# Order of VectorE's low parts, selections and scaling, and of ScalarE's copies around the pair of groups 6 and 7, and one more warming matmul

**Profiler page.** The page is one execution under the profiler, slowest core; times in us unless marked ns, Lnnn a source line. Parts: engine busy times, 40 slices in busy tenths (PEclk is TensorE's granted clock), DMA queues, the critical chain, the costliest instruction groups (busy, mean ns, idle before and its releaser), DMA issues.

```text
span 189.6 us, 2681 instructions
## 1 busy us (share of the span) xinstructions
PE 183.6 (97%) x922; PEld 154.4 (81%) x922; DVE 143.0 (75%) x193; ACT 94.7 (50%) x149; POOL 70.1 (37%) x111
## 2 busy tenths in 40 slices
PE   7999999999999999999999889999999999999994
PEld 3588887888887888886888668889999999999994
DVE  0799987997998968978879845667686777777743
ACT  2555076395276944153380536506565656565600
POOL 6002877000000078920000006515586666676700
PEclk9999999999999999999999999999999999999999
DMA  6997996000000000000000035525878888788534
GB/s 179 284 361 259 425 425 252 0 2 0 3 2 0 0 2 3 0 0 0 0 0 3 6 49 207 140 55 153 277 278 271 289 268 280 277 289 254 202 122 155
DMA packets 14813, 27.35 MB, mean 144 GB/s; under 512 B 2608, under 2 KB 5072, under 8 KB 13904
## 3 DMA queue, kind: packets, MB, share of 16 engines
q1 hardware_dynamic: 14128, 26.66, 41.4%
q10 hardware_dynamic: 672, 0.52, 1.0%
HBM read 18.71 MB, written 8.47 MB: 143 GB/s over the span
## 4 chain that ended last, share of the span: by engine, by line
PE 83%; DVE 10%; ACT 3%; issue 2%; DVEq 0%; ACTq 0%
PE k_ps L799 13%; PE y_ps L714 7%; PE y_ps L715 7%; PE y_ps L716 7%; PE k_ps L781 6%; PE k_ps L783 5%; PE k_ps L782 5%; DVE low_sel L1022 3%; PE k_ps L800 3%; PE low_ps L708 2%; PE low_ps L709 2%; PE low_ps L710 2%; PE y_ps L721 2%; DVE phase L1042 2%; PE y_ps L730 2%; PE y_ps L734 2%
## 5 line engine op out<-in xcount | busy, mean ns | idle before, releaser
L504 POOL TENSOR_TENSOR t_lo<-w_raw,t_hi 128x512 fp32r<-128x512 f32 x32 | 41.2, 1290 | 32.1 <-ACT t_hi L573 32.1
L1094 DVE COPY_PREDICATED x_all<-len_mask,k_ps 128x512 f32<-128x512 int32 x31 | 23.3, 753 | 15.9 <-PE k_ps L783 15.9
L567 ACT CAST xs_hi<-x_all 128x512 fp32r<-128x512 f32 x32 | 19.9, 622 | 25.8 <-PE k_ps L783 25.8
L714 PE MATMUL y_ps<-x_hi,w_hi 128*128 128x512 f32 x72 | 28.2, 392 | 0.0
L715 PE MATMUL y_ps<-x_hi,w_lo 128*128 128x512 f32 x72 | 28.1, 390 | 0.0
L716 PE MATMUL y_ps<-x_lo,w_hi 128*128 128x512 f32 x72 | 28.1, 390 | 0.0
L1022 DVE COPY_PREDICATED low_sel<-lab_mask,low_ps 32x512 f32<-32x512 int32 x32 | 23.4, 733 | 1.7 <-DVE mag L1063 0.2
L1034 DVE TENSOR_TENSOR xs_lo<-x_all,xs_hi 128x512 fp32r<-128x512 f32 x32 | 23.3, 732 | 0.0
L781 PE MATMUL k_ps<-xs_hi,t_hi 128*128 128x384 f32 (+1 forms) x68 | 22.3, 327 | 0.0
L573 ACT CAST t_hi<-w_raw 128x512 fp32r<-128x512 f32 x32 | 19.7, 616 | 4.0 <-DMA w_raw<-k_pad 4.0
L782 PE MATMUL k_ps<-xs_hi,t_lo 128*128 128x384 f32 (+1 forms) x68 | 20.8, 306 | 0.0
(11 more groups left out here) (218 smaller groups left out, 402.3 us busy)
## 6 DMA issues: line engine op xcount, KB each, us to landing
w_raw<-k_pad SPq DMA_DIRECT2D x32, 256.0 KB, 4.2
out<-x_all SPq DMA_DIRECT2D x31, 256.0 KB, 3.4
x_all<-in_xt SPq DMA_DIRECT2D x7, 1024.0 KB, 11.8
w_raw<-in_wt SPq DMA_DIRECT2D x3, 256.0 KB, 4.5
x_all<-in_xt SPq DMA_DIRECT2D x3, 256.0 KB, 3.9
a_raw<-in_a_lab SPq DMA_DIRECT2D x1, 320.0 KB, 4.3
w_raw<-in_wt ACTq DMA_DIRECT2D x1, 256.0 KB, 3.2
x_all<-in_xt ACTq DMA_DIRECT2D x1, 256.0 KB, 4.3
```

The lines of the kernel that those rows point to most:

```text
L504: g.tensor_tensor(t_lo[:, k % TR, :], t_raw[:, k % RAW, ::-1], f32(t_hi[:, k % TR, :]), ALU.subtract).then_inc(t_lo_done, 1)
L567: s.copy(xs_hi[:, h % XR, :], x_all[:, h, :]).then_inc(xs_hi_done, 1)
L714: mm(o, w_hi[:, c, cols(d)], moving(x_hi, g, c), start=(c == 0), stop=False, skip_group_check=True)
L1094: v.copy_predicated(x_all[:, h, :], mask, y2_ps[h % 2]).then_inc(o_done, 1)
```

**Timings so far.**

- time, median of 3 runs: 191.73 us (191.28 to 191.76)
- the profiled execution's own time: 191.29 us
- its span, first to last instruction: 189.6 us
- TensorE busy: 183.6 us, 97%
- VectorE busy: 143.0 us, 75%
- ScalarE busy: 94.7 us, 50%
- GpSimd busy: 70.1 us, 37%
- granted clock of TensorE in all 40 slices: 9 (90% or more)

**Task.**

```python
# layer 0: a linear map plus a low-rank term whose A depends on the sample's label
base  = einsum('bsi,oi->bso', x, W)
low   = einsum('bsi,bir->bsr', x, lora_A[label])      # 5 labels, rank 32
x     = x + base + einsum('bsr,or->bso', low, lora_B) * 0.5
# layer 1: a state-space convolution over the 512 positions, one kernel K per head
dt, A = exp(log_dt), -exp(log_A_real) + 1j * A_imag
Ct    = C * (exp(A*dt) - 1) / A
K     = 2 * einsum('hn,hnl->hl', Ct, exp(A*dt * arange(512))).real
y     = irfft(rfft(x, 1024) * rfft(K, 1024))[..., :512] + x * D
x     = x + y * (arange(512) < length[b])
```

**Patch.** Three things move and one is added. VectorE's low parts T3 and T2 go from ahead of group 5's selections to behind the scaling k_scale; its low part number 3 of the weights' sums goes from ahead of group 7's selections to behind its stack. On ScalarE the copy of K goes ahead of group 6's stack, and group 7's stack goes between the two copies of M1. WARM is 7 and not 6.

```diff
-WARM = 6
+WARM = 7
 # ScalarE, the pair
+                copy_k()
                 stack_low(g)
-                copy_k()
                 ...
                 for d in range(2):
                     act.wait_ge(m_done, m_at(i, "M1", d + 1))
                     s.copy(x_all[:, heads_a, cols(2 + d)], alpha[d]...).then_inc(alpha_read, 1)
-                stack_low(g + 1)
+                    if d == 0:
+                        stack_low(g + 1)
 # VectorE, groups 4 and 5
                 if g == DVE_KGEN + 1:
                     for name in sum_order:
                         sum_x(0, name)
+                if g == FIRST - 1:
+                    k_scale()
                     split_op_lo(0, "T3")
                     split_op_lo(0, "T2")
-                if g == FIRST - 1:
-                    k_scale()
                     k_factors_lo()
                     length_mask()
 # VectorE, the pair
                 select_low(g)
+                select_low(g + 1)
                 if i == 0:
                     split_s_lo(3)
-                select_low(g + 1)
```

**Estimate beforehand.** TensorE, busy almost end to end, was taken as the bound, with three mendable stalls of about 2.4 us. The moves' -1.75 and the seventh matmul's +0.21 gave -1.54 us, 190.2 from the median; range 189.5 to 190.9.

**Effect.** Run time went down by 1.1%.

The changed kernel takes 190.03 us (median of 6 runs, 189.27 to 190.37), the one before 191.66 (6 runs, 191.28 to 192.18); the ratio is 0.9889, with an interval of 0.9855 to 0.9922. The profiled execution has a span of 188.5 us for 189.6, and its own time is 190.22. The forecast was 190.2.

The account below looks back on a forecast made before the run.

Parts of the forecast that it names:

- step (5): At the start: one more warming matmul delays the first fold and costs 0.21 us, with bounds 0 and 0.42.
- (1) T3 and T2: On VectorE: group 5's selections start 1.23 us earlier, the 0.57 us stall goes, 0.38 us is left at group 6's selections.
- (2) K's copy: On ScalarE: M1's stall for K's copy goes, 0.91 us, and ScalarE is free for group 6's stack by 0.2 us.
- (3) The stacks: Group 7's stack comes at 108.89, L860 at 109.72 and not 111.47; a third stall of some 0.6 us remains.
- The sum of the moves: At L860, without the seventh matmul: 1.75 us gained, 109.72 for 111.47.
- (4) What comes late next: Behind L860: M7 has 0.65 us in hand, Toeplitz loads begin about 1 us earlier, and nothing is lost.
- signs of being wrong: M7 waiting for VectorE, group 6's selections behind 101, first chunk 0.4 or more later, or pass 2 waiting at its start.
- extra wait: Rival: TensorE stops ahead of M7 or K's copy delays group 6's stack, 0.3 to 0.9 us lost; 190.5 to 191.1, chance 0.12.
- that rival: K's copy and VectorE's selections slow each other, 2 us lost on the chain; 191.7, chance 0.07.
- The slower case: At the start: the first chunk's twelve matmuls run at the low clock, costing 2.3 us; 192.5, chance 0.05.
- The lower case: At the start: longer warming levels the 0.45 us between the runs; 189.7, chance 0.14.

Follow-up runs that it names:

- mask_warm7: The changed kernel with the length mask moved from ahead of T4's low part to behind the two sums with M6, seven warming matmuls: 189.87 us.
- warm7_only: The kernel before with seven warming matmuls for six and nothing else changed: 191.93 us, ratio 0.9986.
- split_only: The kernel before with only T3's and T2's low parts moved behind the scaling, six warming matmuls: 191.47 us, ratio 0.9961.
- both_warm4: The changed kernel with the length mask behind the sums with M6, K's copy behind group 6's stack again, and four warming matmuls: 190.59 us.

**Why the prediction was right.**

The time came out at 190.03 for 190.2, and the moves by the mechanism told. That the two lie so close is in part luck, by step (5). By its steps:

- **(1) T3 and T2.** Right: group 5's selections start as their sums end (84.29, sums to 83.86 + 0.39 = 84.25), the wait at L721 is gone, and nobody waited for T3's low part. Mis-sized: from the sums' end to group 6's selections it had been put at 100.59 - 83.47 = 17.12 us, and it is 16.92. The low parts start 0.08 before the scaling has ended (93.55 for 92.94 + 0.69) and lead on to fac_lo in 2.27 us, where 2.40 had been taken from an instance that went over into selections.
- **(2) K's copy.** Right: no wait at M1, and ScalarE free 0.18 us ahead of group 6's stack where 0.2 had been worked out. mask_warm7 then showed how thin that was.
- **(3) The stacks.** Right in kind: M1's second copy behind the stack, L861 0.83 us behind it, and a third wait left, 0.50 us for "some 0.6". Mis-sized: the selections of group 7 follow the stack of group 6 by 0.81 us and not 0.72, since they wait for that stack and s_lo(3) hadn't.
- **The sum of the moves** had been 1.75 us; 1.84 to 1.87 are measured. The two errors, 0.20 more and 0.09 less, make up the difference.
- **(4) What comes late next.** Right: the sums with M6 run at 111.02, M7 begins at 112.35 with no wait, 1.94 behind L861 as before (1.93), and pass 2 doesn't wait. The first load of Toeplitz rows, counted from the last low sum, comes 1.09 us earlier than before (111.09 less 83.86, for 111.40 less 83.08), where about 1 had been worked out.
- **(5) The seventh matmul.** The term of 0.21 us is what failed, though the total survived it. (The difference of the ends, 6.31 less 6.08, is 0.23; what was taken is the middle of 0 and 0.42.) The step took the fold's first end from one profile and held the clock's rise fixed. In the changed kernel's profile the fold is taken up 0.75 us later (6.87 for 6.12), since the second passes ran at the low level; over the profiles the last low sum is 0.12 us later than with six; and in the runs of warm7_only nothing is to be seen. The mark set for it, a first fold's end at 6.3, was missed, and pass 2 began at 124.81 and not at 124.3. One of the prediction's own signs of being wrong came up in this profile: the first chunk began 0.76 us later (7.88 for 7.12), and 0.4 had been the limit. The profiled execution fell by 1.07 us where the sum says 1.54. The median fell by 1.63, which is 1.84 less 0.21; but the four pairs with and without the seventh matmul put its price anywhere from -0.07 to 0.56, so that this closes is luck and no support for the term.
- **The rivals.** No extra wait arose ahead of M7. Group 6's selections took 3.05 us for 3.04 though K's copy ran beside their last third, so that rival fell. The slower case, with the first chunk at the low level, was priced at 2.3 us and given 0.05; the mechanism is real, but it was seen with six and four matmuls (split_only, both_warm4) and in none of the four profiles with seven. In split_only the last low sum is 1.86 us later than before's, for the 2.3 priced. The lower case, levelling the start, has its half in the narrower spread.

**What to carry to other kernels.**

Price a stall not by itself but by the chain that ends last behind it: three stalls priced at 2.4 us gave 1.84, one alone handed back 0.41 at the next, and only the edit on the engine that was last added in full. When an order is changed on one engine, go over the order on its partner again: K's copy first was worth 0.66 us, and harmful by 0.35 once VectorE had been relieved. Where the start varies from run to run, read the gain between two events behind it, and don't take the effect of the start from one profile.

**What the runs showed of the hardware.**

- TensorE's clock rose anywhere between about 4.0 and over 8 us in kernels whose first 3.7 us are the same. The last low sum of group 5, which also hangs on the loads of x, lay over 1.9 us with six warming matmuls (eight profiles) and over 0.2 us with seven (four).
- A VectorE instruction can start before the one ahead of it has ended: T3's low part by 0.08 us (93.55 for 92.94 + 0.69), and two low parts of 1.22 us each and the step to fac_lo took 2.27. That it needs nothing of the one ahead isn't enough: w_lo needs nothing of the stack, and started 0.04 us behind its end (110.30 for 109.58 + 0.68). What decides was not tested. Group 7's selections, which wait for group 6's stack, started 0.13 us behind its end (105.79 for 104.98 + 0.68).
- ScalarE's copy of 128x1024 out of PSUM (103.06 to 104.08) beside the last third of VectorE's four selections out of other banks (101.17 to 104.22) slowed neither: 3.05 us for 3.04, and 1.02 for 1.01.
